# Other score tiles for the key chunks, value tiles, maxima and low parts of a cross-attention

### What does this kernel compute?

```python
# x: 8 x 64 x 256; ctx_1024: 8 x 1601 x 256; 16 heads of 16
def _L0_xattn_ref(x, mem, W_kv, W_q, W_proj, b_proj):
    kv = (mem @ W_kv).reshape(B, Nkv, 2, HEADS, HEAD_DIM)
    k = kv[:, :, 0].transpose(0, 2, 1, 3)
    v = kv[:, :, 1].transpose(0, 2, 1, 3)
    q = (x @ W_q).reshape(B, Nq, HEADS, HEAD_DIM).transpose(0, 2, 1, 3)
    attn = jax.nn.softmax(jnp.einsum('bhqd,bhkd->bhqk', q, k) * SCALE, axis=-1)
    out = jnp.einsum('bhqk,bhkd->bhqd', attn, v)
    return out.transpose(0, 2, 1, 3).reshape(B, Nq, C) @ W_proj + b_proj
...
x = x + _L0_xattn_ref(_layernorm(x), ctx_1024, ...)
x = x + _L0_attn_ref(_layernorm(x), ...)   # sigmoid attention over 64 rows
x = x + _L0_ffn_ref(_layernorm(x), ...)    # attention among the 32 top-gated rows
```

### Which lines change?

Only lists of positions change. `KEYS_AT` and `AHEAD_AT` count half score tiles, the others score tiles; the last value tile moves from score tile 23 to 25, the first maxima from 7 to 5, and `DVE_LO` goes from eight tiles to four, so GpSimd makes 22 tiles of low parts a batch instead of 18.

```diff
-KEYS_AT = [3, 8, 10, 11]
-AHEAD_AT = [36, 38, 44, 50]
-A_AT = [7, 7, 8, 8, 9, 9, 10, 10, 11, 11, 12, 12, 13, 13, 14, 14, 15, 15, 16, 16, 17, 17, 18, 18, 19, 19, 20, 21, 22, 22, 23, 23]
-V_AT = [(0, 0), (3, 3), (7, 7), (7, 7), (9, 9), (9, 10), (11, 11), (12, 12), (13, 13), (14, 15), (15, 16), (17, 17), (22, 23)]
+KEYS_AT = [2, 4, 4, 8]
+AHEAD_AT = [30, 32, 44, 47]
+A_AT = [5, 5, 6, 6, 8, 8, 9, 9, 10, 10, 11, 11, 12, 12, 12, 13, 13, 14, 14, 15, 15, 16, 16, 18, 19, 19, 20, 20, 21, 21, 22, 22]
+V_AT = [(0, 0), (2, 3), (4, 5), (6, 6), (7, 7), (9, 9), (9, 10), (11, 11), (12, 12), (13, 14), (19, 20), (21, 21), (25, 25)]
 M_AT, T_AT = 24, 25
-CTX_AT = [3, 4, 6, 12]
-DVE_LO = [1, 2, 4, 5, 6, 17, 20, 24]
+CTX_AT = [3, 3, 7, 10]
+DVE_LO = [1, 4, 7, 24]
```

### What does the profiler show before the change?

How to read it: one execution, slowest core, us unless ns; L and a number is a source line. 1 busy time by engine, 2 the same in 40 slices (tenths; PEclk the granted TensorE clock), 3 DMA queues, 4 the chain that set the end, 5 groups by cost and what they waited for, 6 DMA issues and landing times.

```text
span 398.8 us, 10961 instructions
## 1 busy us (share of the span) xinstructions
PE 365.5 (92%) x4447; PEld 269.6 (68%) x4447; DVE 337.6 (85%) x711; ACT 229.9 (58%) x482; POOL 237.7 (60%) x239
## 2 busy tenths in 40 slices
PE   7989979999999999999999998999998698987967
PEld 3445557876877687768767875877787585666755
DVE  3749959999999999999999999999899888778632
ACT  2342256666666666756675666666765685561710
POOL 2596048766874986498558867675587678421000
PEclk9999999999999999999999999999999999999977
DMA  8577554117504540667386027410640000000001
GB/s 289 207 180 189 165 141 106 43 39 240 128 12 159 144 114 2 217 137 244 150 253 140 22 72 220 101 25 2 140 112 2 2 3 2 0 0 2 1 3 54
DMA packets 15243, 40.53 MB, mean 102 GB/s; under 512 B 3796, under 2 KB 5460, under 8 KB 15188
## 3 DMA queue, kind: packets, MB, share of 16 engines
q1 hardware_dynamic: 14152, 37.99, 33.9%
q0 software_dynamic: 768, 1.57, 1.6%
q10 hardware_dynamic: 272, 0.26, 0.2%
HBM read 18.04 MB, written 0.52 MB: 47 GB/s over the span
## 4 chain that ended last, share of the span: by engine, by line
PE 52%; DVE 33%; ACT 5%; SPq 3%; issue 3%; POOL 2%; DMA 1%; ACTq 0%; DVEq 0%; POOLq 0%
PE pj L1133 19%; DVE unit_max L868 11%; DVE probs_lo L378 9%; PE max_banks L1149 9%; PE bank L1062 6%; PE acc_banks L1084 4%; DVE k_lo L857 4%; SPq L414 3%; PE max_banks L906 3%; DVE v_stack L862 2%; PE acc_banks L938 2%; PE acc_banks L1087 2%; PE pj L938 2%; ACT probs L639 2%; DMA k_stack<-k_hi 1%
## 5 line engine op out<-in xcount | busy, mean ns | idle before, releaser
L378 POOL TENSOR_TENSOR probs_lo<-probs 128x512 f16<-128x512 f32 x136 | 151.4, 1122 | 89.9 <-ACT probs L639 88.4
L639 ACT ACTIVATE probs<-bank 128x512 f32<-128x512 f32 (+1 forms) x208 | 120.8, 597 | 54.5 <-PE bank L1062 51.1
L868 DVE TENSOR_REDUCE unit_max<-max_banks 128x1 f32<-128x401 f32 x256 | 134.8, 567 | 9.6 <-PE max_banks L1149 8.8
L1149 PE MATMUL max_banks<-k_stack,q_stack_all 96*128 96x401 f16 x256 | 84.6, 335 | 6.2 <-DVE unit_max L868 4.6
L1062 PE MATMUL bank<-q_stack_all,k_stack 98*128 98x128 f16 (+1 forms) x832 | 79.1, 219 | 2.8 <-ACT probs L639 1.3
L378 DVE TENSOR_TENSOR probs_lo<-probs 128x512 f16<-128x512 f32 (+1 forms) x72 | 78.7, 1101 | 2.6 <-ACT probs L639 2.3
L1084 PE MATMUL acc_banks<-v_stack,probs 128*128 128x65 f16 (+1 forms) x832 | 73.7, 192 | 3.9 <-DVE probs_lo L378 3.7
L1087 PE MATMUL acc_banks<-v_stack,probs_lo 128*128 128x33 f16 (+1 forms) x832 | 70.5, 178 | 0.0
L1062 PEld LDWEIGHTS bank<-q_stack_all,k_stack 98*128 98x128 f16 (+1 forms) x832 | 58.6, 98 | 15.0 <-ACT probs L639 3.2
L1084 PEld LDWEIGHTS acc_banks<-v_stack,probs 128*128 128x128 bf16 (+1 forms) x832 | 61.2, 97 | 10.1 <-DVE probs_lo L378 4.2
L1087 PEld LDWEIGHTS acc_banks<-v_stack,probs_lo 128*128 128x128 f16 (+1 forms) x832 | 54.8, 96 | 9.5
(11 more groups left out here) (198 smaller groups left out, 426.6 us busy)
## 6 DMA issues: line engine op xcount, KB each, us to landing
k_stack<-k_hi SPq DMA_DIRECT2D x128, 100.1 KB, 2.2
ctx<-ctxT SPq DMA_DIRECT2D x7, 1601.0 KB, 7.1
k_stack<-k_lo SPq DMA_DIRECT2D x64, 100.1 KB, 2.2
q_stack_all<-k_stack POOLq DMA_DIRECT2D x24, 64.0 KB, 2.7
w_attn_sb<-w_attn SPq DMA_DIRECT2D x1, 1024.0 KB, 8.0
w_ffn_sb<-w_ffn SPq DMA_DIRECT2D x1, 1024.0 KB, 10.0
vectors<-vecs SPq DMA_DIRECT2D x1, 896.0 KB, 5.8
ctx<-ctxT SPq DMA_DIRECT2D x1, 801.0 KB, 7.2
```

The source lines that it names most:

```text
L378: eng.tensor_tensor(out=Plo[0:kn, g, :], in0=P32[0:kn, g, :], in1=P32[0:kn, g, :].bitcast(bf16)[:, 1::2], op=ALU.subtract).then_inc(done, 1)
L639: act.activation(P32[0:kn, g, :], bank[i % 2][0:kn, :], ACT.Exp, bias=EXP_SHIFT, scale=EXP_SCALE).then_inc(exp_done, 1)
L868: dve.tensor_reduce(m2[:, u // 4, u % 4:u % 4 + 1], ab2[:, u % 2, 0:UW], AX.X, ALU.max)\
L1149: pe.matmul(ab2[:, u % 2, 0:UW], Qall[0:96, g, n, :], Ks[nb][0:96, g, a:a + UW], start=True, stop=True).then_inc(a_ready, 1)
```

### How long did it take before?

| | |
|---|---|
| time, median of 3 (lowest to highest) | 399.99 us (397.39 to 404.26) |
| profiled execution: time, span | 400.73 us, 398.8 us |
| TensorE busy (matmul) | 365.5 us, 92% |
| VectorE busy | 337.6 us, 85% |
| ScalarE busy | 229.9 us, 58% |
| GpSimd busy | 237.7 us, 60% |
| chain that ended last, by engine | PE 52%, DVE 33%, ACT 5%, SyncE's queue 3% |

### What was predicted before the run?

TensorE (35.84 of 37.30 us a batch) and VectorE (35.25) were both taken to bound it. Terms of -1.5, +2 and about 1.7 spent before were put near -0.2 a batch, -1.5 us in all: 398.5 us, range 389 to 409.

### What happened to the run time?

Change in run time: +4.5%.

The changed kernel takes 415.09 us (median of 4 executions, 414.59 to 419.84) against 401.24 us before: a ratio of 1.045, 95% interval 1.036 to 1.054; the medians differ by 14 us. All ratios here compare only the fast executions of the two kernels, those within about 1.5% of the fastest of their kernel, so they are not the quotients of the medians (here 1.035). Its profiled execution took 414.59 us with a span of 412.7 us.

The account below looks back on a forecast made before the run.

Parts of the forecast that it names:

- some 2 us at the first maxima: TensorE's expected wait at a batch's first score maxima, about 2 us, with its remaining work unhindered afterwards.
- they can't start much sooner: Key copies, issued from 165.24 behind the context load, could hardly start sooner, though the maxima come 2.9 us sooner.
- the way to the other side: Case for a slower kernel: load and copies share DMA engines, maxima 2 us later still, 7 x 2 = 14 us, so 414 us.
- A load that reaches GpSimd late: Context load reaches GpSimd at about 172 instead of 169.06, putting two context pieces ahead of score tile 3's low part.
- GpSimd's extra low parts: Four low parts a batch, 4.4 us of VectorE's time, go to GpSimd, which has over 10 us free.
- +2 at the maxima, of which about 1.7 were spent before anyway on work now done behind it: Per batch, TensorE waits 2 us at the first maxima, about 1.7 of it offset by time already spent before.
- VectorE's waits: Near a batch's end VectorE stops holding TensorE: a gain of 1.5 us a batch, at most 1.46.
- near -0.2 us a batch: The forecast's net change per batch from its three terms, or -1.5 us in all.

### Why was the prediction wrong?

**The main cause.** The last value tile was moved from score tile 23 to 25, so the 1.6 MB load of the next context, which waits for it, moved to half a microsecond ahead of the twelve copies of key parts in the same queue. At the starts of the five steady batches the copies landed 2.9 to 4.3 us after issue (medians) instead of 2.2 to 2.4, while the maxima that read them had been put two score tiles earlier. TensorE waited 1.70 to 2.91 us for them in each of these batches, 11.4 us in all against 1.0 before, and these batches became 12.1 us longer. With only the bytes of that load cut, to 128 of 1601 columns, the kernel took 0.988 of the time before instead of 1.045, and the waits for copies 1.0 us; with only the one value tile put back it took 1.011, and the waits 0.4 us. The other 1.1% of that last kernel was not traced to one move.

The Trainium skill, page "DMA: Bandwidth & Descriptors", section "Queues, rings and completion order", says that each DMA engine consumes the descriptors of a ring in order. The trace is in line with it: in one batch the twelfth copy, behind the load in the queue, was issued 6.7 us after the batch's first scores instead of 8.4, and the maxima that wait for it started at 11.0 us instead of 10.6.

**What was right, and what was luck.** The place and the size of the wait were named ahead: some 2 us at the first maxima (mean measured: 11.4/5 = 2.3 us). The reason given was not what the runs showed: the copies were to be late because they can't start much sooner, but the twelfth was issued 1.7 us sooner after the batch's first scores, and without the load's bytes TensorE's waits for the copies came to 1.0 us in five batches. That the load's bytes would delay the copies was in the forecast only as an extra 2 us on the way to the other side, by shared DMA engines; whether it is the sharing or the order in the queue that delays them, the runs do not separate. A load that reaches GpSimd late was named too: there it began 5.3 us after the batch's first scores instead of 3.8. GpSimd's extra low parts cost nothing in the changed kernel, as forecast: TensorE's waits for them stayed at 0.5 us. The strongest way to the other side gave 414 us, and 415.09 came, but by luck: it was added up as 2 us more of waiting in each of seven batches, and the loss was one wait of 2.3 us, counted in full, in each of five, with the clock on top.

**The step that failed: "+2 at the maxima, of which about 1.7 were spent before anyway on work now done behind it".** This set the wait off against time that TensorE was losing before. But TensorE had only 1.46 us free in a batch, and the gain of 1.5 us for VectorE's waits had used all of it. Nor do the terms as written give the near -0.2 us a batch behind the 398.5 us: -1.5, +2 and -1.7 make -1.2. Measured, a batch became 2.4 us longer. Over the five batches the waits for copies grew by 10.4 us and the falls of the clock cost 2.3; TensorE's other idle time shrank by 3.0 us, but its busy time at the full clock grew by 2.5, so almost nothing was left to pay for the wait. With the load's bytes gone the changed kernel's five batches took 186.60 us, or 37.3 each: a batch without such a wait is as long as one before, and a wait of 2.3 us lengthens it by about that. The unhindered first batch of the changed kernel shows the same: 36.73 us between its transposes (53.08 to 89.81), against 36.58 before (52.85 to 89.43).

**The term for VectorE's waits, -1.5 us a batch, came out near zero.** VectorE's busy time in a batch did fall from 35.4 to 31.4 us. But 186.60 us with the load's bytes cut against 187.18 us before says that this was worth 0.1 us a batch. TensorE's idle time did fall, from 1.6 to 1.1 us a batch, but its busy time rose from 35.85 to 36.26 us with as many products. Why the same products are busy for longer in the new order is not shown.

**A term that was left out: the clock.** After some of the waits TensorE ran at half the granted clock for about 3 us, in two of five batches in one profile of the changed kernel and four of five in another. TensorE's busy time in such a batch was 37.5 us against 36.3, so a fall cost 1.1 us. With products of zeros put into the wait the clock stayed at full in all five.

**The range** went with the sum: 389 to 409 us treated the waits as mostly paid for, and gave slower by over 2% a chance of 0.24, too little for a wait that had been worked out at 2 us in a batch that TensorE already filled to 96%.

### What carries over to other kernels?

When a step is moved in a list, look for the transfer that it releases, and for what stands behind that transfer in the same queue: here one projection, moved by two score tiles, put 1.6 MB ahead of copies that the critical engine was about to ask for. The price of that transfer was its place and its bytes, and a reader's deadline moved earlier by the same change made it worse. On an engine that was 96% busy the wait counted in full; set a wait off only against idle time that the trace shows in that stretch, and count that idle time once. Eight products of zeros in the wait kept TensorE's clock at full here, but the batches with them were no shorter in the profiles than those of the changed kernel's first profile (199.64 against 199.32 us), so whether such filling pays is open.

### What did the runs show of the hardware?

The granted clock of TensorE fell from 2.4 to 1.2 GHz after an idle time of 2 to 3 us, and not during it. In one batch of the changed kernel a wait of 2.22 us ended at 182.97; the granted clock was 1.00 during the wait (180.80 to 182.90) and 0.50 from 183.20 to 186.50. Matmuls of 256 columns that start 0.11 us apart at the full clock started 0.21 us apart in that stretch:

```profile
184.22 0.42 PE L1133 MATMUL pj<-w_kv_hi,ctx 128*128 128x256 f16 x1
184.43 0.42 PE L1133 MATMUL pj<-w_kv_lo,ctx 128*128 128x256 f16 x1
...
187.09 0.27 PE L1133 MATMUL pj<-w_kv_hi,ctx 128*128 128x256 f16 x1
187.21 0.27 PE L1133 MATMUL pj<-w_kv_lo,ctx 128*128 128x256 f16 x1
```

It did not fall after every wait of that profile: those of 2.91 and 2.22 us were followed by a fall, those of 2.15, 1.70 and 2.40 us were not. So the length of the wait alone doesn't settle it. The Trainium skill, page "TensorE: Matmul & The Clock Gate", section "HAM oscillation — how this bites in real kernels", describes waits for a DMA after which each stretch of work starts at the low clock. The trace agrees in part: a fall came with two and four of the five waits in two profiles of the changed kernel, but the work began at the full clock and the fall came behind its start, 0.2 us in the batch above and 1.4 us in the first one (103.22 to 104.6).
